# Second-layer attention: normalisation, turn and output product by halves of the heads

## The diff under test

`norm` and `turn` get one more index, the half of the heads s, and each becomes two steps that stand side by side where the one stood. Each works on 256 elements (16 columns for the power) instead of 512 (32 columns). The output product is split by its two halves of the contraction: `out1` does half 0 and waits for all turns but the last, `rest1` does half 1 into the same bank. `end` now stands behind `rest1`. The other steps keep their order and their banks. The last steps of the program show it:

```diff
-    turn/3/0 score/3/1/3/2@4 gate/65@3 back/3/1/2 up/64@1 values/3/1/3@5 back/3/1/3 gate/66@6 down/62 norm/3/1 fin/2@3
-    down/63 up/65@4 up/66@3 gate/67@6 up/67 turn/3/1 down/64 down/65 end/3 down/66 down/67 out1/3@6 fin/3@0
+    turn/3/0/0 turn/3/0/1 score/3/1/3/2@4 gate/65@3 back/3/1/2 up/64@1 values/3/1/3@5 back/3/1/3 gate/66@6 down/62
+    norm/3/1/0 norm/3/1/1 fin/2@3 down/63 up/65@4 up/66@3 gate/67@6 up/67 turn/3/1/0 turn/3/1/1 down/64 down/65
+    down/66 down/67 out1/3@6 rest1/3 end/3 fin/3@0
...
-                   oc_done=CB * GROUPS, osq=CB, ms_done=CB, orms_done=CB, 
-                   oct_sb=CB, s1_ps=1, s1_read=1, fth_done=1, fg_done=1, fin_ps=1, out_done=1, out_stored=16)
+                   oc_done=CB * GROUPS, osq=2 * CB, ms_done=2 * CB, orms_done=2 * CB,
+                   oct_sb=2 * CB, s1_ps=1, s1_read=1, fth_done=1, fg_done=1, fin_ps=1, out_done=1, out_stored=16)
...
                 elif kind == "out1":
-                    pe.wait_ge(s_oct_sb, at(c, "oct_sb", CB))
-                    for f in range(2):
-                        last = mm(one_bank(step), wo1s[:, f, :], oct_[:, f, :], start=(f == 0), stop=(f == 1))
-                    last.then_inc(s_s1_ps, 1)
+                    pe.wait_ge(s_oct_sb, at(c, "oct_sb", 2 * CB - 1))
+                    mm(one_bank(step), wo1s[:, 0, :], oct_[:, 0, :], start=True, stop=False, skip_group_check=True)
+                elif kind == "rest1":
+                    pe.wait_ge(s_oct_sb, at(c, "oct_sb", 2 * CB))
+                    mm(one_bank(("out1", c)), wo1s[:, 1, :], oct_[:, 1, :], start=False, stop=True, skip_group_check=True).then_inc(s_s1_ps, 1)
...
# ScalarE
                 elif kind == "norm":
-                    b = rest[0]
-                    act.wait_ge(s_oc_done, group(c, b, GROUPS))
-                    A(osq[:, :, :], oc[:, 2 * b:2 * b + 2, :], ACT.Square).then_inc(s_osq, 1)
+                    b, s = rest
+                    act.wait_ge(s_oc_done, group(c, b, 2 * s + 2))
+                    if c or b:
+                        act.wait_ge(s_ms_done, at(c, "ms_done", 2 * b + s - 1))
+                    A(osq[:, s, :], oc[:, 2 * b + s, :], ACT.Square).then_inc(s_osq, 1)
...
# GpSimd
                 elif kind == "norm":
-                    b = rest[0]
-                    pool.wait_ge(s_ms_done, at(c, "ms_done", b + 1))
-                    pw(orms[:, b, :, :], oms[:, b, :, :], minus_half[:, :].rearrange("p (a b) -> p a b", a=2), ALU.pow).then_inc(s_orms_done, 1)
+                    b, s = rest
+                    pool.wait_ge(s_ms_done, at(c, "ms_done", 2 * b + s + 1))
+                    pw(orms[:, b, s, :], oms[:, b, s, :], minus_half[:, 0:HEADS], ALU.pow).then_inc(s_orms_done, 1)
...
# VectorE
                 elif kind == "norm":
-                    b = rest[0]
-                    dve.wait_ge(s_oc_done, group(c, b, GROUPS))
-                    dve.wait_ge(s_osq, at(c, "osq", b + 1))
-                    link(V.reduce_sum(oms[:, b, :, :].rearrange("p q h -> p (q h)"),
-                                      osq[:, :, :].rearrange("p q (h d) -> p (q h) d", d=DV), AX))
-                    V.tensor_scalar(oms[:, b, :, :], oms[:, b, :, :], 1.0 / DV, EPS, ALU.mult, ALU.add).then_inc(s_ms_done, 1)
+                    b, s = rest
+                    dve.wait_ge(s_osq, at(c, "osq", 2 * b + s + 1))
+                    link(V.reduce_sum(oms[:, b, s, :], osq[:, s, :].rearrange("p (h d) -> p h d", d=DV), AX))
+                    V.tensor_scalar(oms[:, b, s, :], oms[:, b, s, :], 1.0 / DV, EPS, ALU.mult, ALU.add).then_inc(s_ms_done, 1)
                 elif kind == "turn":
-                    b = rest[0]
-                    k = slice(2 * b, 2 * b + 2)
-                    dve.wait_ge(s_orms_done, at(c, "orms_done", b + 1))
+                    b, s = rest
+                    dve.wait_ge(s_orms_done, at(c, "orms_done", 2 * b + s + 1))
                     if c:
                         dve.wait_ge(s_s1_ps, at(c - 1, "s1_ps", 1))
-                    if c or b:
-                        dve.wait_ge(s_oct_sb, at(c, "oct_sb", b))
-                    link(V.tensor_tensor(on[:, :, :].rearrange("p q (h d) -> p (q h) d", d=DV),
-                                         oc[:, k, :].rearrange("p q (h d) -> p (q h) d", d=DV),
-                                         wide(orms[:, b, :, :].rearrange("p q h -> p (q h)"), DV), ALU.mult))
-                    V.transpose(oct_[:, :, b * SEQ:(b + 1) * SEQ], on[:, :, :]).then_inc(s_oct_sb, 1)
+                    if c or b or s:
+                        dve.wait_ge(s_oct_sb, at(c, "oct_sb", 2 * b + s))
+                    link(V.tensor_tensor(on[:, s, :].rearrange("p (h d) -> p h d", d=DV),
+                                         oc[:, 2 * b + s, :].rearrange("p (h d) -> p h d", d=DV), wide(orms[:, b, s, :], DV), ALU.mult))
+                    V.transpose(oct_[:, s, b * SEQ:(b + 1) * SEQ], on[:, s, :]).then_inc(s_oct_sb, 1)
```

More of the change, by code:

```diff
@@ L104 @@
     queries1/0@5 hidden1/1@2 keys1/0@5 store/0 scale0/2 out0/1@1 choose1/0 turn0/2@3 keys0/2@5 router0/2 inner0/2@3
[L105 to L109, removed]
+    back0/1 norm1/1 fetch/0/0 values1/0@3 gate/0@6 weights1/0@1 scores0/2@3 max/0/0/0/0@0 max/0/0/0/1@5
+    max/0/0/0/2@0 max/0/0/1/0@2 max/0/0/1/1@5 scale1/1 turn1/1@1 max/0/0/1/2@2 max/0/0/2/0@5 wb/0 max/0/0/2/1@1
+    max/0/0/2/2@3 gate/1@0 up/0@6 gate/2@2 max/0/0/3/0@0 max/0/0/3/1@3 queries1/1@5 picks0/2@1 max/0/0/3/2@3 wb/1
+    fetch/0/1 router1/1@0 down/0 probs0/2@4 minus/0/0@6 up/1@2 max/0/1/0/0@4 max/0/1/0/1@0 max/0/1/0/2@2 gate/3@6
+    down/1 max/0/1/1/0@4 score/0/0/0/0@0 score/0/0/0/1@2 up/2@6 max/0/1/1/1@4 max/0/1/1/2@0 score/0/0/0/2@2 down/2
     score/0/0/1/0@2 score/0/0/1/1@4 up/3@6 score/0/0/1/2@0 wb/2 max/0/1/2/0@2 wb/3 max/0/1/2/1@4 gate/4@6 keys1/1@0
@@ L114 @@
     gate/8@0 back/0/0/2 up/7@4 max/1/0/0/0@5 max/1/0/0/1@2 max/1/0/0/2@0 down/7 gate/9@6 values/0/0/3@4
[L115 to L123, removed]
@@ L124 @@
-    out1/0@4 wb/11 gate/18@5 up/17@6 score/1/0/1/2@0 max/1/1/2/2@2 values/1/0/0@4 max/1/1/3/0@0 max/1/1/3/1@2 fin/0@6
+    score/0/1/0/0@0 score/0/1/0/1@2 gate/10@5 wb/5 back/0/0/3 up/8@6 wb/6 score/0/1/0/2@0 max/1/0/1/0@2 down/8
+    up/9@6 score/0/1/1/0@4 score/0/1/1/1@2 max/1/0/1/1@0 values/0/1/0@6 max/1/0/1/2@2 score/0/1/1/2@0 up/10@5
+    gate/11@4 back/0/1/0 down/9 gate/12@3 up/11@2 score/0/1/2/0@0 score/0/1/2/1@5 values/0/1/1@4 score/0/1/2/2@0
+    score/0/1/3/0@2 gate/13@5 back/0/1/1 up/12@6 score/0/1/3/1@0 max/1/0/2/0@2 values/0/1/2@4 max/1/0/2/1@0
@@ new lines @@
+    back/0/1/2 score/0/1/3/2@2 max/1/0/2/2@5 norm/0/0/0 norm/0/0/1 choose1/1 wb/7 down/10 hidden0/2@0 down/11
+    down/12 up/13@6 fetch/1/1 max/1/0/3/0@1 max/1/0/3/1@4 values/0/1/3@6 max/1/0/3/2@2 max/1/1/0/0@0 turn/0/0/0
+    turn/0/0/1 gate/14@4 gate/15@5 max/1/1/0/1@2 hidden1/2@0 back/0/1/3 minus/1/0@5 up/14@4 up/15@6 norm/0/1/0
+    norm/0/1/1 values1/1@2 weights1/1@4 max/1/1/0/2@5 max/1/1/1/0@0 max/1/1/1/1@2 wb/8 gate/16@4 down/13
+    score/1/0/0/0@5 score/1/0/0/1@0 down/14 down/15 up/16 max/1/1/1/2@5 turn/0/1/0 turn/0/1/1 score/1/0/0/2@2
@@ L125 @@
+    score/1/0/1/0@0 wb/9 wb/10 gate/17@4 max/1/1/2/0@5 max/1/1/2/1@2 score/1/0/1/1@0 down/16 out1/0@4 rest1/0 end/0
+    wb/11 gate/18@5 up/17@6 score/1/0/1/2@0 max/1/1/2/2@2 values/1/0/0@4 max/1/1/3/0@0 max/1/1/3/1@2 fin/0@6
     back/1/0/0 gate/19@5 out0/2@0 up/18@6 max/1/1/3/2@4 back0/2 down/17 gate/20@3 down/18 norm1/2 score/1/0/2/0@0
@@ L134 @@
     gate/28@1 up/27@0 picks0/3@2 max/2/0/1/1@5 gate/29@1 up/28@4 max/2/0/1/2@5 max/2/0/2/0@2 max/2/0/2/1@0 gate/30@4
[L135 to L158, removed]
@@ L159 @@
-    down/56 gate/59@3 wb/28 wb/29 up/57@2 up/58@5 up/59@0 gate/60@2 back/3/0/3 values/3/0/3@6 score/3/1/0/2@3
-    score/3/1/1/0@1 gate/61@5 down/57 score/3/1/1/1@0 wb/30 score/3/1/1/2@3 down/58 up/60@6 gate/62@0 up/61@5 wb/31
-    norm/3/0 gate/63@6 score/3/1/2/0@3 back/3/1/0 values/3/1/0@0 values/3/1/1@1 score/3/1/2/1@5 score/3/1/2/2@2
+    norm/1/0/0 norm/1/0/1 wb/15 fetch/2/1 wb/16 down/26 down/27 probs0/3@5 max/2/0/2/2@0 max/2/0/3/0@2 max/2/0/3/1@5
+    values/1/1/3@4 max/2/0/3/2@0 gate/31@3 gate/32@2 up/29@6 up/30@5 hidden0/3@0 turn/1/0/0 turn/1/0/1 down/28
@@ new lines @@
+    back/1/1/3 down/29 minus/2/0@3 wb/17 max/2/1/0/0@0 max/2/1/0/1@4 norm/1/1/0 norm/1/1/1 max/2/1/0/2@2 up/31@6
+    hidden1/3@0 score/2/0/0/0@4 up/32@3 wb/18 wb/19 gate/33@0 down/30 score/2/0/0/1@3 score/2/0/0/2@5
+    score/2/0/1/0@1 down/31 turn/1/1/0 turn/1/1/1 up/33 down/32 max/2/1/1/0@5 max/2/1/1/1@3 max/2/1/1/2@1 down/33
+    gate/34@5 out1/1@6 rest1/1 max/2/1/2/0@0 max/2/1/2/1@4 up/34@2 gate/35@3 gate/36@0 end/1 out0/3@4 up/35@6
+    fin/1@3 back0/3 values1/2@1 norm1/3 down/34 max/2/1/2/2@4 score/2/0/1/1@0 score/2/0/1/2@2 gate/37@6 down/35
@@ new lines @@
+    up/36@0 max/2/1/3/0@1 max/2/1/3/1@5 back/2/0/0 values/2/0/0@3 scale1/3 turn1/3@0 gate/38@4 up/37@2 queries1/3@0
```

(24 more changed lines are left out.)

## The program it belongs to

```python
# inside _L1_attn_ref, per sequence; H = 16 heads, dh = 8
attn = softmax(A1) - lam * softmax(A2)              # A1, A2: causal scores
O = jnp.einsum('bhnm,bhmd->bhnd', attn, V)
rms = jnp.sqrt(jnp.mean(O * O, axis=-1, keepdims=True) + EPS)
O = O / rms * rms_scale * (1.0 - LAMBDA_INIT)
Oc = O.transpose(0, 2, 1, 3).reshape(b, n, H * 2 * dh)
return Oc @ Wo.T
# the layer: x = x + s * silu(g), s this attention, g 32 routed experts (top 8) and a shared one
```

## The kernel as it stood

| what | value |
| --- | --- |
| median of 3 runs | 477.0 us (476.57 to 478.2) |
| span of the profiled execution | 475.8 us |
| TensorE busy | 447.1 us (94%), 3046 matmuls |
| VectorE busy | 382.6 us (80%), 814 instructions |
| ScalarE busy | 280.1 us (59%), 456 instructions |
| GpSimd busy | 264.6 us (56%), 236 instructions |
| chain that ended last, by engine | PE 70%, DVE 17%, POOL 3%, ACT 2% |

### Its profile

How to read it: one execution, slowest core, us unless ns; L and a number is a source line. 1 busy time by engine, 2 the same in 40 slices (tenths; PEclk the granted TensorE clock), 3 DMA queues, 4 the chain that set the end, 5 groups by cost and what they waited for, 6 DMA issues and landing times.

```text
span 475.8 us, 8534 instructions
## 1 busy us (share of the span) xinstructions
PE 447.1 (94%) x3046; PEld 219.7 (46%) x3046; DVE 382.6 (80%) x814; ACT 280.1 (59%) x456; POOL 264.6 (56%) x236
## 2 busy tenths in 40 slices
PE   7898797799999999999979999999999999999995
PEld 5555345454444445454434544464434354434331
DVE  2545349988998898888978996879889999976894
ACT  3655465357657735738866544457784656567641
POOL 6140451136646675717854476626778467557982
PEclk9999799799999999999989999999999999999999
DMA  7910179847961810313677491014792653122100
GB/s 266 365 28 1 36 243 147 168 62 220 227 131 47 159 20 10 90 46 92 189 182 123 110 157 50 1 45 127 244 187 47 131 97 94 45 69 69 46 23 22
DMA packets 54952, 52.54 MB, mean 110 GB/s; under 512 B 5086, under 2 KB 44542, under 8 KB 54270
## 3 DMA queue, kind: packets, MB, share of 16 engines
q1 hardware_dynamic: 54910, 52.00, 45.8%
HBM read 37.47 MB, written 13.89 MB: 108 GB/s over the span
## 4 chain that ended last, share of the span: by engine, by line
PE 70%; DVE 17%; issue 4%; POOL 3%; ACT 2%; DMA 2%; POOLq 1%; SPq 1%; DVEq 0%; ACTq 0%
PE banks L799 10%; PE banks L806 9%; PE banks L818 8%; PE banks L837 8%; PE banks L889 6%; PE banks L738 3%; PE banks L729 3%; PE banks L753 3%; PE banks L732 3%; DVE nmax L1352 3%; PE banks L831 3%; PE banks L777 3%; PE banks L894 3%; DMA oc<-in_x 2%; DVE h L1328 2%
## 5 line engine op out<-in xcount | busy, mean ns | idle before, releaser
L1152 POOL TENSOR_TENSOR gb<-gb,wb 128x512 f32<-128x512 f32 x64 | 85.2, 1336 | 77.7 <-ACT gb L1041 70.0
L1056 ACT ACTIVATE pk<-banks 128x1024 f32<-128x1024 f32 x96 | 94.6, 1024 | 32.8 <-PE banks L837 31.2
L1145 POOL TENSOR_SCALAR_AFFINE_SELECT pk<-pk 128x512 f32<-128x512 f32 (+1 forms) x96 | 80.5, 851 | 39.0 <-ACT pk L1056 38.9
L1038 ACT ACTIVATE gt<-banks,bgh 128x512 f32<-128x512 f32 (+1 forms) x68 | 46.7, 686 | 76.2 <-PE banks L799 57.4
L1352 DVE TENSOR_REDUCE nmax<-banks 128x8 f32<-128x1024 f32 x64 | 76.1, 1216 | 5.8 <-PE banks L837 5.7
L799 PE MATMUL banks<-xnt,wg 128*128 128x512 f32 x128 | 67.8, 622 | 0.0
L806 PE MATMUL banks<-xnt,wu 128*128 128x512 f32 x128 | 65.7, 609 | 0.9 <-DVE out_tok L1410 0.7
L818 PE MATMUL banks<-h,wd 128*128 128x512 f32 x128 | 65.5, 610 | 0.8 <-DVE h L1335 0.8
L1335 DVE SCALAR_TENSOR_TENSOR h<-banks,bu,h 128x512 f32<-128x512 f32 x64 | 48.1, 751 | 12.3 <-PE banks L806 10.4
L1328 DVE SCALAR_TENSOR_TENSOR h<-gt,gb 128x512 f32<-128x512 f32 x64 | 50.7, 793 | 2.9 <-POOL gb L1152 2.8
L1156 POOL TENSOR_TENSOR orms<-oms,minus_half 128x32 f32<-128x32 f32 x8 | 43.9, 5483 | 10.3 <-DVE oms L1385 10.3
(11 more groups left out here) (261 smaller groups left out, 678.0 us busy)
## 6 DMA issues: line engine op xcount, KB each, us to landing
wb<-wt_scratch SPq DMA_DIRECT2D x64, 256.0 KB, 4.1
parts_scratch<-parts SPq DMA_DIRECT2D x16, 384.0 KB, 3.1
qa<-parts_scratch SPq DMA_DIRECT2D x32, 192.0 KB, 5.4
ka<-parts_scratch SPq DMA_DIRECT2D x32, 192.0 KB, 6.5
parts_scratch<-parts SPq DMA_DIRECT2D x16, 256.0 KB, 3.3
parts_scratch<-parts SPq DMA_DIRECT2D x16, 128.0 KB, 2.7
ha<-in_wkq SPq DMA_DIRECT2D x1, 1024.0 KB, 4.9
wb<-in_wvo SPq DMA_DIRECT2D x1, 1024.0 KB, 7.6
```

The lines of the kernel that those rows point to most:

```text
L1038: A(gt[0:rows, c % 2, :], one_bank(step)[0:rows, :], ACT.Tanh, bias=bgh[0:rows, j:j + 1], scale=0.5).then_inc(s_gate_act, 1)
L1056: A(dst.rearrange("p (h m) q -> p m h q", m=2), two_banks(step).rearrange("p m (h q) -> p m h q", q=cols), ACT.Exp, scale=SCALE1).then_inc ...
L1145: pool.affine_select(out=dst, in_=dst, compare_op=ALU.is_ge, fill=0.0, base=0, pattern=[[0, heads], [1, P]], channel_multiplier=-1).then_i ...
L1152: pw(gb[:, c % 2, :], gb[:, c % 2, :], wb[:, k % 2, j % 2, :], ALU.mult).then_inc(s_ga_done, 1)
```

## Expected

TensorE, 94% busy, was taken to bound the middle, the last normalisation's chain the end. Output gain -0.5 us plus VectorE cost 0.9, less 0.7 allowance, made 477.0 - 0.3 us: 476.7 us, between 475.0 and 478.3.

## Timing with the edit

Change in run time: +0.99%.

The changed kernel takes 480.48 us (median of 4 runs, 479.44 to 483.72) against 476.78 us (475.64 to 478.2) before: ratio 1.0099, 95% interval 1.0056 to 1.0142. It is slower by 1%, above the range of the prediction.

A forecast was written before the change was run, and what follows sets the result against it.

The forecast's parts named there:

- TensorE bounds the middle, and VectorE's extra cost shows by its 17% of the chain, 0.9 us: Eight normalisations: of VectorE's 5.4 us more fixed cost, about 0.9 us shows, as VectorE carries 17% of the chain.
- Four times 0.17 us more for each normalisation, 5.4 us in all: VectorE, 8 normalisations: halves add 4 x 0.17 = 0.7 us fixed cost to each, 5.4 us in all.
- An allowance of 0.7 us for halves that come early: Whole kernel: 0.7 us taken off the +0.4 us sum for halves that come early.
- The power in two pieces is longer by 0.4 us and costs nothing net: GpSimd's power, three places in the chain: pair 0.4 us longer but starts about 0.35 us earlier, nothing net.
- The output products end 0.5 us earlier: Kernel's end: first output product no longer waits for the second half; output products end 0.5 us before 470.37.
- A faster kernel is the strongest other way, if halves that start earlier bring later work forward: Eight places: earlier starts bring VectorE's and GpSimd's later work forward 0.3 us each on the chain, 474.5 us; faster 0.22.

The follow-up runs named there:

- VectorE's part: The kernel before with only VectorE's sum, epsilon, product and transpose as pairs of halves; ScalarE, GpSimd's power and TensorE as before: 484.94 us, ratio 1.0155.

## Looking back

### Why the prediction was wrong

**The main cause of the loss.** The change cost 3.7 us (476.78 to 480.48 us), where 476.7 us, practically no change, was predicted. The cause is the product and the transpose by halves on VectorE, which walks its steps in one fixed order. With only the turn and the output product divided, and the normalisation whole, the kernel took 483.42 us against 476.5; with only the squares and powers divided it took 477.71 us. Twice the instructions cost in two ways. First, added time: with each transpose made twice in the kernel before, 5.9 us more of an instruction that kept its length everywhere, the kernel took 3.7 us more (ratio 1.0075, 1.0047 to 1.0102). About half of this is a later wait: 1.8 of the 3.4 us that the doubled turns added to TensorE's lag (how much later its matmuls start than in the kernel before) arose at one expert's product, which VectorE now began behind a running GpSimd product and which took 1.50 us instead of 0.68. Second, waits of the added instruction itself: with each product made twice, about the same dose, the kernel took 12.7 us more (1.026), as the second products took up to 1.65 us instead of 0.68. In the changed kernel the products are busy 9.7 us instead of 6.8, and VectorE as a whole 390.1 us instead of 382.6.

The Trainium skill, page "SBUF — State Buffer", section "Who interferes with whom", has the rule: a VectorE instruction with two inputs in SBUF contends with a GpSimd instruction that reads SBUF, for a port pair that is locked by one of them at a time, and the order of issue decides which one waits. With GpSimd's multiplications the traces agree: VectorE's product, which reads two SBUF tiles, stretched from 0.41 to 0.93 us beside one, while the transpose, with one input, kept 0.445 us in all 16 places. With its powers they do not, as said below.

**Step by step.**

- "TensorE bounds the middle, and VectorE's extra cost shows by its 17% of the chain, 0.9 us": this is the step that failed. A share of the chain says how long an engine was the last to be waited for, not what a further microsecond on it costs. With a share of 17% in the same kernel a dose of 5.9 us on VectorE cost 3.7, a share of 0.6 (0.4 to 0.8). The slack was short: at one expert VectorE was 0.37 us ahead of GpSimd's next product, and a delay of 0.95 us lost that lead and 2.0 us of TensorE's time. In the changed kernel VectorE's share of the chain went from 17% to 31%.
- "Four times 0.17 us more for each normalisation, 5.4 us in all": right for the fixed cost, and short of the waits. Sums, epsilons and transposes grew by 1.1, 1.9 and 1.4 us, and the products at their shortest times by 1.1, together 5.5 us. The waits for GpSimd were missing from the sum: over their shortest times the products lost 3.1 us after and 1.4 before, and other instructions that came late met GpSimd's too, as the experts' products h<-gt,gb with 52.6 us instead of 50.7. VectorE's total is 7.5 us more.
- "An allowance of 0.7 us for halves that come early": nothing of it was found. In the fixed order the two halves of every step stand side by side, so nothing comes between that could use the first half.
- "The power in two pieces is longer by 0.4 us and costs nothing net": its length was right (two of 2.90 us instead of one of 5.43). Squares and powers divided alone cost 1.2 us of kernel (0.2 to 2.4), not zero, but are not the main cause.
- "The output products end 0.5 us earlier": right. TensorE's lag behind the kernel before shrank from 4.55 to 3.87 us at this point. The kernel was slower all the same, since the turns before had lost more.
- "A faster kernel is the strongest other way, if halves that start earlier bring later work forward": no such gain was found, and this was the wrong rival to price. What came, VectorE's added work passing on to TensorE, stood in the sum with a sixth of its 5.4 us.

**What stays open.** The parts do not add up: by the medians, VectorE's part divided without the rest cost 8.4 us and the turn with the output product 6.9, more than the whole change with 3.7. By the ratios the gap is smaller: 1.0155 (1.0126 to 1.0185) and 1.0112 (1.0068 to 1.0157) against 1.0099 (1.0056 to 1.0142), so the turn and the whole change cannot be told apart. The early output product, which VectorE's part lacked, explains about 1.2 us of its excess.

TensorE's clock has a small share in this. Stretches at half clock differ between executions: one at 37.9 us raised the lag by 1.7 us with VectorE's part alone, and one of 3.4 us at 247 us slowed the profiled kernel before by 2.3 us. The mean granted clock of the runs was 0.984 before, 0.980 with either of those two kernels, 0.982 with the transposes and 0.979 with the products made twice, and 0.983 with the whole change. 0.004 less is 1.9 us of clock lost; over the 37 runs of the kernel before, each us of clock lost went with 0.4 us of time, so 0.8 us of either excess is an estimate for the clock. It does not make the loss: the changed kernel with both products of a turn back to back ran at 0.985 and still took 1.0% more. Whether a divided kernel itself brings more such stretches stays open.

For the changed kernel the profiled pair ends 3.9 us apart: 1.9 us from the start of the program, less the 2.3 us that the stretch at 247 us cost the kernel before, plus 5.0 us at the places of the change, less 0.7 at its end.

### What to carry to other kernels

Before an instruction is divided, price the engine that has to issue the halves by its slack in that stretch, not by its share of the chain: a dose (an instruction made twice, same output) measures this in one run. On VectorE count the instructions with two SBUF inputs that run beside GpSimd's multiplications: each more of them was one more place to wait, by up to 1.1 us here, and a delay of less than 1 us made later ones wait too. Halves gained time here only where another engine started on the first one meanwhile, at the output product at the end. Dividing the last turn alone should keep that gain; this wasn't tried.

### What the runs showed of the hardware

The power on GpSimd did not hold VectorE as GpSimd's product did. In the kernel before, the power ran from 461.36 to 466.79 us, and beside it (timeline of VectorE):
```profile
461.79 0.68 DVE L1328 SCALAR_TENSOR_TENSOR h<-gt,gb 128x512 f32<-128x512 f32 x1
...
463.17 0.68 DVE L1328 SCALAR_TENSOR_TENSOR h<-gt,gb 128x512 f32<-128x512 f32 x1
```
All eight experts' products of this kind that ran within a power in the kernel before took 0.68 us. In the changed kernel the same instruction took 1.49 us when it began behind a GpSimd product of 1.26 us. Each that began behind one, two before and five in the changed kernel, ended 0.55 us after it, so it waited for its end. The power reads SBUF as well, so by the rule of the Trainium skill's page "SBUF — State Buffer", section "Who interferes with whom", it would have held VectorE too; here the measurement differs from the page, and the measurement decides.

Two products in VectorE's queue with nothing between them did not keep GpSimd out. In the changed kernel with both products of a turn made back to back, GpSimd's product came in between them at 281 us, and the pair took 1.83 us; the undisturbed pair at 378 us took 0.75.
